# Second router's logits as further columns of the value and output projections

### What is the reference?

```python
h = h + _L1_attn_ref(_layernorm(h), log_slope, Wq, Wk, Wv, Wo, Wg1, Wg2, ln_w, ln_b)
h = h + _L1_ffn_ref(_layernorm(h), router_w, w1, w2)

def _L1_attn_ref(x, ...):                     # 12 heads of 16
    q, k, v = silu(x @ Wq), silu(x @ Wk), silu(x @ Wv)
    energy = einsum('bhnd,bhmd->bhnm', q, k) * decay        # causal
    out = einsum('bhnm,bhmd->bhnd', energy, v) * sigmoid(x @ Wg1 @ Wg2)
    return _layernorm(out @ Wo, ln_w, ln_b)

def _L1_ffn_ref(x, router_w, w1, w2):         # router_w: 8 x 192
    logits = x @ router_w.T                   # best 2 of 8 experts for each token
    ...
```

### What was edited?

The router's logits of a tile are linear in its normalised row, so the kernel no longer transposes the normalised output and no longer multiplies it with the router's weights. `H`, `xn`, `wo`, `lnw` and the attention's output become 200 columns wide (`XW`), and the last 8 columns carry the logits along: the value projection gets the router's weights as 8 more columns, `input_logits` on VectorE reads them from the value bank and rescales them by the input norm's variance and root, the output projection gets 8 more columns (`woT` times the scaled router's weights, halved like the rest), and the residual sum and the last norm run over 200 columns. `router_weights` on VectorE and `router_sums` and `router_output` on TensorE prepare these columns ahead of the loop, after the first expert stage. `project` waits for `ext_ready` in addition, which `input_logits` raises. For the last tile VectorE normalises the 8 columns alone, and GpSimd the 192 others. `route(1)` reads the logits from `xn`. The fillers (products whose result is not used) ahead of the loop are 29 in place of 33, and behind it 14 in place of 8.

```diff
 
             def residual(t):
 
-                pool.wait_ge(xn_ready, T + HALF + t + 1)
-                nc.gpsimd.tensor_tensor(H[:, t, :], H[:, t, :], lnw[:, 1, :], ALU.add).then_inc(res_ready, 1)
+                pool.wait_ge(ext_ready, t + 1)
+                nc.gpsimd.tensor_tensor(H_all[:, t, :], H_all[:, t, :], lnw[:, 1, :], ALU.add).then_inc(res_ready, 1)
 
             def norm_out(t):
 
                 root(4, t, 1, t + 1)
-                if t == T - 1:
-                    return
                 pool.wait_ge(rstd_ready[4], t + 1)
-                nc.gpsimd.tensor_scalar(xn[:, t, :], H[:, t, :], mv[:, 4, t, 0:1], rstd[:, 4, t:t + 1],
+                n = XW if t < T - 1 else D
+                nc.gpsimd.tensor_scalar(xn_all[:, t, 0:n], H_all[:, t, 0:n], mv[:, 4, t, 0:1], rstd[:, 4, t:t + 1],
                                         ALU.subtract, ALU.mult).then_inc(xn_last, 1)
 
             def queries_decayed(t):
...
 
             norm_in(0)
             norm_in(1)
-            residual(0)
-            residual(1)
             norm_in(2)
-            residual(2)
+            pool.wait_ge(router_ready, 2)
             for t in range(T + 1):
                 if t >= 1:
                     root(3, t - 1, 1, t)
...
                     queries_decayed(t + 1)
                 if t + 3 < T:
                     norm_in(t + 3)
-                    residual(t + 3)
+                if t < T:
+                    residual(t)
                 if t >= 1:
                     norm_out(t - 1)
             mlp(1)
...
             mlp(0)
 
 
-            pe.wait_ge(lw_in, 112)
+            pe.wait_ge(lw_in, 128)
             for c in range(2):
-                last = mm(bank(GV_BANK, P, D, c * D), wg12[:, 0, c * D2:c * D2 + P], wg12[:, 1, :])
-            last.then_inc(wg_done, 1)
+                mm(bank(GV_BANK, P, D, c * D), wg12[:, 0, c * D2:c * D2 + P], wg12[:, 1, :])
+            for c in range(3):
+                last = mm(bank(OUT_BANK, P, E), ones[D2:P, :], wr_part[:, c, :], c == 0, c == 2)
+            last.then_inc(router_sum, 1)
+
+            def router_sums():
+
+                pe.wait_ge(router_ready, 1)
+                for c in range(3):
+                    last = mm(bank(OUT_BANK, P, 2 * E, 2 * E), ones[D2:P, :],
+                              router[D2:P, c].rearrange("p k e -> p (k e)"), c == 0, c == 2)
+                last.then_inc(router_sum, 1)
+
+            def router_output():
+
+                pe.wait_ge(router_ready, 2)
+                pe.wait_ge(aw_in, 48)
+                for a, n in ((0, DA), (1, DB)):
+                    for c in range(3):
+                        last = mm(bank(OUT_BANK, n, E, (4 + a) * E), woT[D2:P, c, a * DA:a * DA + n],
+                                  router[D2:P, c, 0, :], c == 0, c == 2)
+                last.then_inc(router_sum, 1)
 
             def transposed(b):
 
                 if b >= 1:
                     pe.wait_ge(batch_copied, b)
-                if b >= 4:
-                    pe.wait_ge(xn_last, b - 3)
-                    for c in range(2):
-                        last = tr(bank(XT_BANK, P, P, c * P), xn[:, b - 4, c * D2:c * D2 + P], ident)
-                if b < T:
-                    pe.wait_ge(xn_ready, T + HALF + b + 1)
-                    for c in range(2):
-                        last = tr(bank(XT_BANK, P, P, (2 + c) * P), xn[:, b, c * D2:c * D2 + P], ident)
+                pe.wait_ge(xn_ready, T + HALF + b + 1)
+                for c in range(2):
+                    last = tr(bank(XT_BANK, P, P, c * P), xn[:, b, c * D2:c * D2 + P], ident)
                 last.then_inc(batch_done, 1)
 
             def project(t):
...
                     pe.wait_ge(kvs_ready, min(t, HALF))
                     pe.wait_ge(v_ready, t)
                     pe.wait_ge(gate_ready, t)
+                    pe.wait_ge(ext_ready, t)
                 if t > HALF:
                     pe.wait_ge(qf_ready, t - HALF)
                 for j in range(3):
...
                             mm(bank(GV_BANK, P, P, j * P), wqk2[D2:P, c, G_A + j * P:G_A + (j + 1) * P], xT[D2:P, t, c, :],
                                c == 0, c == 2)
                         else:
-                            high = mm(bank(GV_BANK, P, D, V_0), xT[D2:P, t, c, :], wqk2[D2:P, c, V_0:W_END], c == 0, c == 2)
+                            high = mm(bank(GV_BANK, P, XW, V_0), xT[D2:P, t, c, :], wqk2[D2:P, c, V_0:W_END + E], c == 0, c == 2)
                 low.then_inc(qk_done, 1)
                 high.then_inc(gv_done, 1)
 
...
                 pe.wait_ge(v_ready, t + 1)
                 if t >= 1:
                     pe.wait_ge(attn_out, t)
-                if t >= 3:
-                    logits(t - 3)
                 if t >= HALF:
                     pe.wait_ge(kvs_ready, t - HALF + 1)
                     pe.wait_ge(qd_ready, t - HALF + 1)
...
                                       t < HALF and odd == 0, odd == 1)
                 last.then_inc(pv_done, 1)
 
-            def logits(t):
-                pe.wait_ge(batch_copied, t + 5)
-                for c in range(2):
-                    last = mm(bank(OUT_BANK, P, E, 2 * P + D + t * E), xT[:, t, c, :], wr[:, c, :], c == 0, c == 1)
-                return last
-
             def out_projected(t):
 
                 pe.wait_ge(og_ready, t + 1)
-                mm(bank(OUT_BANK, P, D, 2 * P), og[:, t % 2, 0:P], wo[:, 0, :], True, False)
-                mm(bank(OUT_BANK, P, D, 2 * P), og[:, t % 2, P:2 * P], wo[:, 1, :], False, True).then_inc(wo_done, 1)
-
-            filler(33, SC_BANK)
+                mm(bank(OUT_BANK, P, XW, 2 * P), og[:, t % 2, 0:P], wo[:, 0, :], True, False)
+                mm(bank(OUT_BANK, P, XW, 2 * P), og[:, t % 2, P:2 * P], wo[:, 1, :], False, True).then_inc(wo_done, 1)
+
+            filler(5, SC_BANK)
+            router_sums()
+            filler(6, SC_BANK)
+            router_output()
+            filler(18, SC_BANK)
             transposed(0)
             pe.wait_ge(wg_ready, 1)
             project(0)
             transposed(1)
             pe.wait_ge(pads_zeroed, 1)
             keys_transposed(0)
-            pe.wait_ge(wo_halved, 1)
+            pe.wait_ge(wg_ready, 2)
             for t in range(T):
                 scores(t)
                 if t < HALF:
...
                     out_projected(t - 1)
                 if t + 1 < T:
                     project(t + 1)
-                transposed(t + 2)
+                if t + 2 < T:
+                    transposed(t + 2)
                 values(t)
                 if t + 1 < HALF:
                     keys_transposed(t + 1)
             pe.wait_ge(pt_ready, 2 * T)
             out_projected(T - 1)
-            transposed(T + 2)
-            filler(2, SC_BANK + 3)
-            pe.wait_ge(attn_out, T)
-            logits(T - 3)
-            logits(T - 2)
-            filler(6, SC_BANK + 3)
-            transposed(T + 3)
-            logits(T - 1).then_inc(logit_done, 1)
+            filler(14, SC_BANK + 3)
             route(1)
             mlp(1)
 
...
                 done.did(act.activation(decT[:, g * P:(g + 1) * P], cst[:, C_IOTA:C_IOTA + P], ACT.Exp,
                                         scale=lsT[:, g:g + 1], bias=lsT[:, g:g + 1]))
             done.did(act.activation(dk[:], ls[:], ACT.Exp, scale=cst[:, C_DK:C_DK + 1]))
-            act.wait_ge(rw_in, 64)
+            act.wait_ge(rw_in, 48)
             mlp(0, ACT.Gelu)
 
-            act.wait_ge(lw_in, 112)
+            act.wait_ge(lw_in, 128)
             act.activation(silu_table[:], ls[:, 0:1], ACT.Silu)
-            act.activation(wo[:], wo[:], ACT.Copy, scale=0.5).then_inc(wo_halved, 1)
-            act.wait_ge(wg_done, 1)
+            act.activation(wo[:, :, 0:D], wo[:, :, 0:D], ACT.Copy, scale=0.5)
+            act.wait_ge(router_sum, 1)
             act.activation(wqk2[D2:P, 0:2, G_A:G_A + D], ps[D2:P, GV_BANK, 0:2 * D].rearrange("p (c n) -> p c n", c=2), ACT.Copy)
             act.activation(wqk2[D2:P, 2, G_A:G_A + D], bank(GV_BANK, D2, D), ACT.Copy).then_inc(wg_ready, 1)
             outputs_in(0)
             for t in range(1, T, 2):
                 act.dma_start(back0[:, 0, t, :], rows_of(y_rows[0], t)).then_inc(back[0][t], 16)
 
+            act.wait_ge(router_sum, 3)
+            act.activation(wo[:, 0, D:XW], bank(OUT_BANK, DA, E, 4 * E), ACT.Copy, scale=0.5)
+            act.activation(wo[0:DB, 1, D:XW], bank(OUT_BANK, DB, E, 5 * E), ACT.Copy, scale=0.5).then_inc(wg_ready, 1)
+
             def batch_copy(b):
 
                 act.wait_ge(batch_done, b + 1)
-                which = slice(0, 1) if b < HALF else slice(0, 2) if b < T else slice(1, 2)
-                at = slice(1, 2) if b < HALF else slice(0, 2) if b < T else slice(0, 1)
-                pair = xT[:].rearrange("p (h b) c n -> p b h (c n)", b=HALF)[:, b % HALF, which, 0:2 * P]
-                last = act.activation(pair, bank(XT_BANK).rearrange("p (h n) -> p h n", h=2)[:, at], ACT.Copy)
```

(114 more changed lines are left out.)

5 lines of the change are left out of this document (removed).

### What did one profiled run look like?

The page is one execution under the profiler, slowest core; times in us unless marked ns, Lnnn a source line. Parts: engine busy times, 40 slices in busy tenths (PEclk is TensorE's granted clock), DMA queues, the critical chain, the costliest instruction groups (busy, mean ns, idle before and its releaser), DMA issues.

```text
span 340.2 us, 9136 instructions
## 1 busy us (share of the span) xinstructions
PE 301.4 (89%) x3377; PEld 242.6 (71%) x3377; DVE 186.4 (55%) x572; ACT 137.6 (40%) x310; POOL 138.6 (41%) x160
## 2 busy tenths in 40 slices
PE   8999999988789999998879999988878999999920
PEld 3884576765379999996368787765337999999910
DVE  6972635484634444442316887564766655565516
ACT  4132222425367666665033454330223544455500
POOL 4771100050474444222342566633034666665320
PEclk9999999999999999999979999997979999999995
DMA  7736993020396666400300000000028766776127
GB/s 194 131 102 214 413 407 118 2 64 31 104 312 191 188 193 194 160 25 24 105 2 2 12 15 12 13 26 12 13 64 268 205 198 186 211 204 196 37 65 249
DMA packets 22633, 43.92 MB, mean 129 GB/s; under 512 B 5045, under 2 KB 13417, under 8 KB 22601
## 3 DMA queue, kind: packets, MB, share of 16 engines
q1 hardware_dynamic: 15416, 33.27, 31.0%
q0 software_dynamic: 4256, 7.92, 8.0%
q10 hardware_dynamic: 2928, 2.29, 2.3%
HBM read 37.37 MB, written 6.10 MB: 128 GB/s over the span
## 4 chain that ended last, share of the span: by engine, by line
PE 68%; DVE 13%; DMA 10%; issue 3%; POOL 2%; ACT 2%; SPq 1%; DVEq 0%; ACTq 0%; POOLq 0%
PE ps L678 63%; PE ps L681 5%; DMA xg<-xn_rows,gid 2%; DMA w2a<-y_rows 2%; DMA w2a<-in_low 2%; DMA w_space<-in_w1a 1%; DMA y_rows<-ys,did 1%; DVE ohr L1720 1%; DMA w_space<-in_w1b 1%; DVE w_space L1468 1%; POOL rstd L576 1%; DVE w2a L1462 1%; DMA xn<-y_rows 1%; POOL xn L646 1%; DVE stats L1619 1%
## 5 line engine op out<-in xcount | busy, mean ns | idle before, releaser
L678 PE MATMUL ps<-xgT,w_space 64*128 64x128 f32 x1092 | 70.0, 276 | 3.0 <-DMA w_space<-in_w1a 1.4
L678 PE MATMUL ps<-w_space,hT 64*128 64x192 f32 x728 | 68.1, 328 | 2.6 <-DVE ys L1818 2.6
L678 PEld LDWEIGHTS ps<-xgT,w_space 64*128 64x128 f32 x1092 | 65.3, 188 | 6.9 <-issue 4.0
L678 PEld LDWEIGHTS ps<-w_space,hT 64*128 64x128 f32 x728 | 59.1, 188 | 3.1 <-issue 3.1
L608 POOL DMA_INDIRECT y_rows<-ys,did x38 | 37.4, 984 | 58.7 <-DVE ys L1818 58.4
L600 POOL DMA_INDIRECT xg<-xn_rows,gid x38 | 36.9, 972 | 41.9 <-DVE did L1747 27.7
L678 PE MATMUL ps<-ones 128*128 128x512 bf16 x173 | 46.1, 412 | 1.0 <-DVE ones L1439 1.0
L576 POOL TENSOR_TENSOR rstd<-var_eps,mhalf 128x1 f32<-128x1 f32 (+1 forms) x28 | 16.7, 596 | 51.4 <-DVE var_eps L1553 51.4
L1801 DVE COPY xgT<-ps 128x256 f32<-128x256 f32 x38 | 16.1, 425 | 33.3 <-PE ps L681 31.2
L678 PEld LDWEIGHTS ps<-ones 128*128 128x128 bf16 x173 | 17.5, 107 | 21.2 <-issue 7.0
L1322 ACT ACTIVATE w_space<-w2b 128x768 f32 x23 | 19.4, 843 | 27.7 <-PE ps L678 19.6
(11 more groups left out here) (208 smaller groups left out, 454.4 us busy)
## 6 DMA issues: line engine op xcount, KB each, us to landing
w_space<-in_w1b SPq DMA_DIRECT2D x23, 384.0 KB, 3.8
w_space<-in_w1a SPq DMA_DIRECT2D x15, 576.0 KB, 3.9
w2a<-in_w2a SPq DMA_DIRECT2D x8, 576.0 KB, 8.1
w2b<-in_w2b SPq DMA_DIRECT2D x8, 384.0 KB, 12.4
xn_rows<-xn SPq DMA_DIRECT2D x16, 96.0 KB, 1.6
region<-bn_rows ACTq DMA_DIRECT2D x2, 384.0 KB
b2a<-in_b2a SPq DMA_DIRECT2D x1, 768.0 KB, 15.3
w2a<-y_rows SPq DMA_DIRECT2D x4, 192.0 KB, 4.2
```

The source lines that it names most:

```text
L678: return nc.tensor.matmul(o, l, r, start=start, stop=stop)
```

### What were the times without the change?

| | |
|---|---|
| median of 3 runs | 342.28 us (341.56 to 346.51) |
| profiled execution, its own time | 342.08 us |
| its span in the trace | 340.2 us |
| granted TensorE clock, mean | 0.972 of full speed |
| TensorE busy, share of the span | 301.4 us, 89% |
| VectorE busy | 186.4 us, 55% |
| ScalarE busy | 137.6 us, 40% |
| GpSimd busy | 138.6 us, 41% |

### What was predicted before the run?

The prediction took TensorE as the limit in the second attention's eight passes. 342.3 us before, plus 10.2 of new waits, minus 5.5 of gains, gave 347.0 us, with 342.5 to 352 in 8 of 10 cases.

### What happened to the run time?

New time over old: 1.031, so slower.

The changed kernel takes 354.14 us (median of 5 executions, 352.46 to 360.06) against 342.28 us before: a ratio of 1.031, with a 95% interval of 1.026 to 1.036. In a second comparison, with 4 executions of the changed kernel and 19 of the kernel before, it was 353.73 against 344.47 us: 1.024, 1.015 to 1.034. The forecast was 347 us, 342.5 to 352.

A forecast was written before the change was run, and what follows sets the result against it.

The forecast's parts named there:

- The forecast of the wait: Second attention: TensorE's projection waits for VectorE's logits read, 1.8 us in passes 0 to 3, 1.0 in 4 to 6.
- the 0.25 us: Between the end of the weighing and TensorE's projection: estimate for a small operation and a semaphore.
- a fall of the granted clock: Gaps on TensorE could lower its granted clock, for 352 us or more; no chance of its own.
- The gains: Second attention and behind its last pass: removed transposes, router's products, a GpSimd wait and chain work save 5.5 us.
- the chain behind the loop: Behind the last pass: normalisation, two transposes, their copy and last product go, except an eight-column operation; 1.9 us saved.
- the forecast's terms: Passes before the last: router's products save 1.5 us, half of the transposes 1.3, the wait for GpSimd's tile 0.53.
- The last pass: Last pass of the second attention: a gain of 0.3 us.
- The eight further columns: Second attention: the added columns cost under 0.1 us a pass.
- The preparation of the router's weights: Ahead of the loop: it fits into the wait for the first layer's rows.
- The rival that the forecast named: Second attention: weighing comes earlier in a longer pass, the read does not hold TensorE, 337 us; no chance of its own.

### Why was the prediction right in its direction and short in its size?

**The main cause.** VectorE's read of eight logits from the value bank was put behind the weighing of the scores in VectorE's order, and TensorE may overwrite that bank only after the read. So it stood seven times, 2.5 us in pass 0, 1.8 us in passes 1 to 3 and 1.1 us in passes 4 to 6: 11.2 us. With those two operations swapped and nothing else, the changed kernel took 340.7 us in place of 353.7, 1% below the kernel before; with the wait put alone into the kernel before, it took 359.2 us against 344.5. The read could have run earlier: once the program had it ahead of the weighing, it started 0.54 us behind the output product, at the point where the weighing had begun. The Trainium skill, page "TensorE: Matmul & The Clock Gate", section "Architectural detail: the array is 16× 32×32, not 1× 128×128", says that VectorE's queue is strictly first in, first out. The trace agrees: in the changed kernel the read started only at 193.82 us, 2.27 us behind the output product, behind both parts of the weighing.

**The forecast of the wait was right in its mechanism and 0.9 us too low.** It had 1.8 us in each of passes 0 to 3 and 1.0 us in each of passes 4 to 6, 10.2 us in all, by putting the end of the weighing, with 0.25 us for a small operation and a semaphore, against the start of the projection in the kernel before. No row stood behind the 0.25 us; measured were 0.34 us in the early passes and 0.44 us in the late ones. The projection so starts 1.86 us later against what precedes it in passes 0 to 3, and 1.2 us later in passes 4 to 6: 11.1 us in all. Pass 0 fits too, for another reason than the forecast gave: its wait is 2.5 us, but the kernel before was idle for 0.66 us at the same place.

**The step that failed: the clock was left out of the sum.** The forecast named a fall of the granted clock as what might lead to 352 us or more, and put no term for it. Behind the wait of 2.5 us the 34 products of the next projection took 4.93 us, against 2.63 us two passes later: 2.3 us, and with the few products behind them 2.6 us in pass 0. With products whose result is not used put into the waits, the 34 took 2.62 us, and the stretch from the first expert stage's last down projection to pass 1's output product took 2.6 us less, in two kernels. The times of those two kernels, on another chip, are too widely spread to show it. The loss differs between executions: in that of 360.1 us the projections of passes 2 and 3 took 4.20 and 4.26 us as well. A low clock behind the loop is not among the shown effects of the wait: the kernel with the wait alone took 2.3 us more there than the kernel before, but a kernel without the wait, with thin products ahead of the loop, took 2.1 us more.

**The gains.** The forecast was 5.5 us for transposes, router's products and the chain behind the loop. Three terms:

- In passes 1 to 6 the forecast's terms give 3.3 us. From the start of each projection to the next output product, where these products stood, the six passes take 33.6 us in place of 36.7: 3.1 us, right. The eight further columns, put at under 0.1 us a pass, cost about 0.07 us: 0.03 us in the output product (0.90 for 0.87 us) and 0.03 us in the projection. With the read moved, passes 1 to 6 as a whole gained only 2.2 us (41.7 to 39.5 us): there the read still holds the projection 0.1 us in passes 1 to 3, and pass 4's output product waits 0.35 us for VectorE.
- Behind the last pass 1.7 us went (output product to count: 10.34 to 8.60 us), where 1.9 were forecast: right.
- The last pass was forecast to gain 0.3 us and took 0.4 us more (5.84 to 6.27 us). Its values do start 0.2 us earlier behind the output product, but the products behind them run slower (2.69 us up to the last output product before, 3.35 us after), at a granted clock of 0.81 over the pass in place of 1.00. That the change slows them is not shown: with thin products ahead of the loop and this pass as before, it took 6.29 us and those products 3.13 us.

**The start was misjudged, without harm.** The preparation of the router's weights was said to fit into the wait for the first layer's rows. It doesn't: fillers and thin products last 0.9 us longer than that wait at full clock. But they took the place of an idle 0.99 us, and the first projection, slow behind it in the execution of the kernel before, ran at full speed. With the thin products alone the kernel before took 345.7 us against 344.5, no measurable change.

**The sum.** From the last down projection of the first expert stage on, in the two traces:

| us | forecast | measured |
|---|---|---|
| later starts of the seven projections | +10.2 | +11.1 |
| clock in pass 0, behind the wait | none | +2.6 |
| passes 1 to 6, without the transposes and router's products | -3.3 | -3.1 |
| last pass | -0.3 | +0.4 |
| chain behind the loop | -1.9 | -1.7 |
| start, ahead of pass 0's scores | 0 | -0.7 |
| behind the count | 0 | +0.5 |
| together | +4.7 | +9.1 |

The clock is the largest of the missing terms; that of the start and those of the last pass and behind the count differ by about as much between executions of kernels that are the same there. The medians say 9.3 us in the comparison with 19 executions of the kernel before. They say 11.9 us in the first, where the kernel before had a median of 342.3 us, 2.2 us below that of the 19; so part of the miss against the forecast of 347 us lies in the number that it started from.

**The rival that the forecast named fell.** It held that the weighing would come earlier in the longer pass and hide the read, for 337 us. The weighing starts when the scores end, 0.54 us behind the start of pass 1's output product in both kernels, so the read is as late as ever behind it; the gains alone show only when the read is moved, and then as 340.7 us.

### What carries over to other kernels?

When a small operation releases a buffer for the engine that sets the pace, look at what stands ahead of it in its own engine's order: here two operations of 1.7 to 1.8 us together stood ahead of one of 0.2 us, and one swap of lines lowered the median by 13 us, of which the traces show 10 us in the part of the kernel that the swap can reach. An average of slack (5.8 us busy of 6.7) says nothing of such a point; set the end of the last operation ahead of it against the start of the one it releases, pass by pass, and subtract the idle time that stood there already. If a new idle time opens on TensorE, add a term for the clock behind it, and let it be a range.

### What did the runs show of the hardware?

- The granted clock fell behind a wait of 2.5 us: TensorE's 34 products took 4.93 us in place of 2.63 in both profiled executions of the changed kernel, where TensorE had also been idle for 1.1 and 0.8 us ahead of that wait, and 4.85 us with the wait alone, where these two were 1.1 and 0.2 us. With the wait cut to 0.8 us, behind idle stretches of 1.1 and 0.8 us, or filled with products, the clock stayed at 1.00. It did not fall behind waits of 1.8 and 1.1 us in the execution of 354.3 us, though in that of 360.1 us it was low behind two waits of 1.79 us. The two levels are 2.4 and 1.2 GHz. The Trainium skill ("TensorE: Matmul & The Clock Gate", "What's actually happening") says that "the default state is throttled, and activity releases the throttle". The filled wait agrees with it.
- A busy TensorE is not sure of its clock. In the stretch with thin products it was busy 17.05 of 17.30 us and was granted 0.70 in one execution, and busy 12.18 of 12.20 us and granted 1.00 in another. Behind the loop of the kernel with filled waits it was busy 8.37 of 9.10 us and was granted 0.50. What decides between them stays open.
- Products whose result is not used can pay for themselves: with 0.9 us more of products ahead of the first transposes, and no idle time, the first 25 products of the projection took 1.69 us in place of 3.10. In another execution with the old start they took 2.19 us, so the gain varies.
